# An embedding tower on Trainium2: table loads over 128 partitions, one-hot products in every second unit, another order of TensorE's work, two strips in layer 1

### Which function is being tuned?

```python
def reference(dense_ctx, ids, tbl_0, ..., tbl_31, W_top1, b_top1, W_top2, b_top2, W_top3):
    e = jnp.stack([tbl_0[ids[:, 0]], ..., tbl_31[ids[:, 31]]], axis=1)   # 512 x 32 x 256
    iu, ju = jnp.triu_indices(32, k=1)
    z = jnp.einsum('bnd,bmd->bnm', e, e)[:, iu, ju]                      # 512 x 496
    h = jnp.concatenate([z, dense_ctx], axis=1)                          # 512 x 512
    h = jnp.maximum(h @ W_top1 + b_top1, 0.0)                            # 512 x 512
    h = jnp.maximum(h @ W_top2 + b_top2, 0.0)                            # 512 x 256
    return h @ W_top3                                                    # 512 x 1
```

### Which lines change?

- The loads of a table, their split and the products run over 128 partitions x 8 rows (the 24 rows behind a table's 1,000 are never picked, since the ids are cut to 999; a table is repeated at the end so that the last load stays inside).
- Picks are made in units 2, 4, 6, 8, 10, 12, 14 and 15. Layer 1 of the first batch waits for four of them. SyncE loads the first table ahead of most else, and a later one after every 16 single rows, not 8. The broadcast ids come in two loads.
- The ring of gathered units has 8 places, not 6.
- TensorE transposes parts 0 and 1 of a unit ahead of the product of the unit before, not part 0 alone. VectorE copies picked columns ahead of its wait for the transposes. The copies of dot products are made in two halves, the second one unit later.
- Layer 1 of the batch of 64 samples (unit 29) goes on two strips of TensorE's columns, 64 samples each, with the parts added by a product with two stacked identities; its layers 2 and 3 move to unit 30.

The diff, cut to its core (declarations, the changed slices of the split and of `ident2`, and the halving of `place_dots` are left out):

```diff
 UNITS = SAMPLES // UNIT
 PARTS = FIELDS // JO
 SLOTS = UNIT // STRIPS
-RING = 6
+RING = 8
 HELD = 3
 TABLE_ROWS = 80500
...
 PICKED = (20, 22, 23, 25, 26, 28, 30, 31)
 PICKED_ROWS = 1000
 ROWS_EACH = 8
-TABLE_P = PICKED_ROWS // ROWS_EACH
 ORDER = [f for f in range(FIELDS) if f not in PICKED] + list(PICKED)
 PICKED_UNIT = 16
 PICKED_FROM = UNIT * PICKED_UNIT
 PICKED_N = SAMPLES - PICKED_FROM
-PICK_AT = {u: f for f, u in enumerate((2, 3, 4, 5, 6, 7, 8, 10))}
-PICKS_UNTIL = (7, 8, 8, 8, 8, 8)
+PICK_AT = {u: f for f, u in enumerate((2, 4, 6, 8, 10, 12, 14, 15))}
+PICKS_UNTIL = (4, 8, 8, 8, 8, 8)
 RAW = 3
 SPLIT = 2
 
 SPREADS = [(4 * n, 4) for n in range(7)] + [(28, 2), (30, 1), (31, 1)]
 BATCHES = [(0, 8), (8, 8), (16, 8), (24, 4), (28, 2), (30, 2)]
-STRIPPED = (4, 5)
+STRIPPED = (3, 4, 5)
+
+PLACE_AT = [[k for k, (first, n) in enumerate(SPREADS) if first + n - 1 == u] for u in range(UNITS)]
+PLACE_REST_AT = [[k for k, (first, n) in enumerate(SPREADS) if first + n - (0 if n == 4 else 1) == u]
+                 for u in range(UNITS)]
 SINGLE = [(UNITS - 2, 0)]
 SINGLE_ROWS = len(SINGLE) * P
 AT_ONCE = 8
...
                 if f >= RAW:
                     sp.wait_ge(high_done, f - RAW + 1)
                     sp.wait_ge(low_done, f - RAW + 1)
-                sp.dma_start(raw[0:TABLE_P, f % RAW, :, :], picked_tables[f]).then_inc(raw_here[f % RAW], 16)
+                sp.dma_start(raw[:, f % RAW, :, :], picked_tables[f]).then_inc(raw_here[f % RAW], 16)
 
             sp.dma_start(ids_sb[:, :], ids).then_inc(ids_here, 16)
             sp.dma_start(slot_row[:, :], slot_rows).then_inc(slot_row_here, 16)
-            sp.dma_start(picked_sb[:, :, :], picked_ids.partition_broadcast(P)).then_inc(picked_here, 16)
+            sp.dma_start(picked_sb[:, 0, :], picked_ids[0, :].partition_broadcast(P)).then_inc(picked_here, 16)
+            load_table(0)
             sp.dma_start(single_sb[:, :], single_ids).then_inc(single_ids_here, 16)
             sp.wait_ge(emb_here[0][1], 16)
             sp.dma_start(dots[0:FIELDS, 0, :], dense_t).then_inc(dense_here, 16)
-            for f in range(RAW):
+            sp.dma_start(picked_sb[:, 1:, :], picked_ids[1:, :].partition_broadcast(P)).then_inc(picked_rest_here, 16)
+            for f in range(1, RAW):
                 load_table(f)
             for j in range(JO):
                 sp.dma_start(w1[:, j, :], w1_in[:, j, :]).then_inc(w1_here, 16)
...
             sp.wait_ge(single_ready, 1)
             held = [sp.alloc_register(f"row{r}") for r in range(AT_ONCE)]
             for i in range(0, SINGLE_ROWS, AT_ONCE):
-                if i // AT_ONCE + RAW < len(PICKED):
-                    load_table(i // AT_ONCE + RAW)
+                if i % (2 * AT_ONCE) == 0 and i // (2 * AT_ONCE) + RAW < len(PICKED):
+                    load_table(i // (2 * AT_ONCE) + RAW)
                 sp.reg_load(held, single_rows[0:1, i:i + AT_ONCE])
                 for r, row in enumerate(held):
                     slot, p = divmod(i + r, P)
...
             split_table(0)
             for u in range(UNITS):
+                if u == 29:
+                    take_part(3)
                 take_embT(u)
                 if u in PICK_AT:
-                    if PICK_AT[u] + 1 < len(PICKED):
-                        split_table(PICK_AT[u] + 1)
                     take_pick(PICK_AT[u])
+                if u == 30:
+                    clip_h2(3)
+                    take_y(3)
+                for k in PLACE_AT[u]:
+                    place_dots(k, 0)
+                if u in PICK_AT and PICK_AT[u] + 1 < len(PICKED):
+                    split_table(PICK_AT[u] + 1)
                 if u in (9, 17, 25):
                     clip_h2(u // 8 - 1)
                     take_y(u // 8 - 1)
-                if u == 29:
-                    clip_h2(3)
-                    take_y(3)
-                for k, (first, n) in enumerate(SPREADS):
-                    if first + n - 1 == u:
-                        place_dots(k)
+                for k in PLACE_REST_AT[u]:
+                    place_dots(k, 1)
                 if u in (8, 16, 24):
                     clip_h1(u // 8 - 1)
-                if u == 28:
+                if u == 29:
                     clip_h1(3)
                 if u == 30:
                     take_part(4)
-                    clip_h1(4)
+            clip_h1(4)
             clip_h2(4)
             take_part(5)
             take_y(4)
...
             def take_embT(u):
-                dve.wait_ge(transposed, u + 1)
                 if u >= HELD:
                     dve.wait_ge(gram_done, u - HELD + 1)
-                last = evict(dve.tensor_copy, u, 0)
                 if u >= PICKED_UNIT:
+                    dve.wait_ge(pick_dve, len(PICKED))
+                    dve.wait_ge(pick_act, len(PICKED))
                     at = UNIT * (u - PICKED_UNIT)
-                    last = dve.tensor_copy(embT[:, u % HELD, :, :, FIELDS - len(PICKED):],
-                                           pickedT[:, :, at:at + UNIT, :])
-                last.then_inc(embT_dve, 1)
+                    dve.tensor_copy(embT[:, u % HELD, :, :, FIELDS - len(PICKED):],
+                                    pickedT[:, :, at:at + UNIT, :])
+                dve.wait_ge(transposed, u + 1)
+                evict(dve.tensor_copy, u, 0).then_inc(embT_dve, 1)
 
             def split_table(f):
 
                 if f >= SPLIT:
                     dve.wait_ge(pick_done, CHUNKS * (f - SPLIT + 1))
                 dve.wait_ge(high_done, f + 1)
-                at = slice(0, TABLE_P)
-                dve.tensor_tensor(low[at, f % SPLIT, :, :], raw[at, f % RAW, :, :],
-                                  high[at, f % SPLIT, :, :].bitcast(fp32), ALU.subtract).then_inc(low_done, 1)
+                dve.tensor_tensor(low[:, f % SPLIT, :, :], raw[:, f % RAW, :, :],
+                                  high[:, f % SPLIT, :, :].bitcast(fp32), ALU.subtract).then_inc(low_done, 1)
 
             def one_hots(f):
 
+                dve.wait_ge(picked_here if f == 0 else picked_rest_here, 16)
                 if f >= 1:
                     dve.wait_ge(pick_done, CHUNKS * f)
                 for s in range(ROWS_EACH):
-                    dve.tensor_scalar(onehot[0:TABLE_P, s, :], picked_sb[0:TABLE_P, f, :],
-                                      float(PICKED_ROWS - 1), slot_row[0:TABLE_P, s:s + 1],
+                    dve.tensor_scalar(onehot[:, s, :], picked_sb[:, f, :],
+                                      float(PICKED_ROWS - 1), slot_row[:, s:s + 1],
                                       ALU.min, ALU.is_equal).then_inc(onehot_done, 1)
...
                                   ALU.add, ALU.max).then_inc(h2_dve, 1)
 
             dve.wait_ge(slot_row_here, 16)
-            dve.wait_ge(picked_here, 16)
             one_hots(0)
             split_table(0)
             for u in range(UNITS):
+                if u == 29:
+                    take_part(3)
                 take_embT(u)
                 if u in PICK_AT:
                     take_pick(PICK_AT[u])
-                    if PICK_AT[u] + 1 < len(PICKED):
+                if u == 30:
+                    clip_h2(3)
+                for k in PLACE_AT[u]:
+                    place_dots(k, 2)
+                if u in PICK_AT and PICK_AT[u] + 1 < len(PICKED):
+                    one_hots(PICK_AT[u] + 1)
+                    if u + 1 in PICK_AT:
                         split_table(PICK_AT[u] + 1)
-                        one_hots(PICK_AT[u] + 1)
+                if u - 1 in PICK_AT and u not in PICK_AT and PICK_AT[u - 1] + 1 < len(PICKED):
+                    split_table(PICK_AT[u - 1] + 1)
                 if u in (9, 17, 25):
                     clip_h2(u // 8 - 1)
-                if u == 29:
-                    clip_h2(3)
-                for k, (first, n) in enumerate(SPREADS):
-                    if first + n - 1 == u:
-                        place_dots(k)
+                for k in PLACE_REST_AT[u]:
+                    place_dots(k, 3)
                 if u in (8, 16, 24):
                     clip_h1(u // 8 - 1)
-                if u == 28:
+                if u == 29:
                     clip_h1(3)
                 if u == 30:
                     take_part(4)
-                    clip_h1(4)
+            clip_h1(4)
             clip_h2(4)
             take_part(5)
             clip_h1(5)
...
                     if c == 0:
                         pe.wait_ge(onehot_done, ROWS_EACH * f + s + 1)
                     for n, part in enumerate((high, low)):
-                        last = pe.matmul(pick_ps(c), part[0:TABLE_P, f % SPLIT, s, P * c:P * (c + 1)],
-                                         onehot[0:TABLE_P, s, :],
+                        last = pe.matmul(pick_ps(c), part[:, f % SPLIT, s, P * c:P * (c + 1)],
+                                         onehot[:, s, :],
                                          start=(s == 0 and n == 0), stop=(s == ROWS_EACH - 1 and n == 1))
```

(61 more changed lines are left out.)

### Where does the old version spend its time?

One profiled execution on the slowest core, in us unless ns is written; L12 is line 12 of the kernel. 1 busy time (PEld: TensorE's weight loads), 2 busy tenths in 40 slices (PEclk: granted clock), 3 DMA queues, 4 the chain that ended last, 5 costly groups with the idle time before them and its releaser, 6 DMA issues.

```text
span 253.6 us, 7110 instructions
## 1 busy us (share of the span) xinstructions
PE 170.9 (67%) x2984; PEld 154.2 (61%) x2984; DVE 93.9 (37%) x239; ACT 64.7 (26%) x159; POOL 115.3 (45%) x116
## 2 busy tenths in 40 slices
PE   0310296838009679296999576985869974999786
PEld 0200286838009568296988465974659954998575
DVE  1600418275044756386113424036250224002651
ACT  0002314150032240603023423024140224001642
POOL 4777878786101754423057777167775130000000
PEclk9999998867756887977999797998555998555797
DMA  5676676955433544513033333123333020000000
GB/s 188 174 211 207 199 226 185 255 172 193 156 126 125 165 145 136 154 64 86 7 88 82 112 98 111 50 65 107 106 106 106 0 65 3 3 0 0 3 4 0
DMA packets 8867, 27.14 MB, mean 107 GB/s; under 512 B 2714, under 2 KB 2971, under 8 KB 7708
## 3 DMA queue, kind: packets, MB, share of 16 engines
q0 software_dynamic: 5328, 14.56, 20.3%
q1 hardware_dynamic: 3076, 12.14, 14.3%
q10 hardware_dynamic: 432, 0.00, 0.1%
HBM read 26.69 MB, written 0.00 MB: 105 GB/s over the span
## 4 chain that ended last, share of the span: by engine, by line
PE 42%; DMA 23%; SPq 15%; DVE 12%; issue 4%; ACT 3%; POOL 0%; ACTq 0%; DVEq 0%
DMA raw<-in_tables 21%; PE mlp_ps L538 16%; SPq L228 13%; PE gram_ps L499 9%; PE embT_ps L482 6%; DVE dots L196 4%; PE mlp_ps L577 4%; DVE embT L203 3%; PE mlp_ps L516 3%; ACT high L281 2%; DVE embT L386 1%; DVE low L396 1%; DMA emb<-in_tables,rows 1%; SPq L229 1%; PE embT_ps L577 1%
## 5 line engine op out<-in xcount | busy, mean ns | idle before, releaser
L258 POOL DMA_INDIRECT emb<-in_tables,rows x111 | 114.8, 1034 | 89.1 <-PE embT_ps L482 57.7
L516 PE MATMUL mlp_ps<-onehot,high 125*128 125x256 f32 x128 | 41.1, 346 | 29.4 <-DVE onehot L404 29.4
L499 PE MATMUL gram_ps<-embT 128*32 128x32 f32 x2048 | 29.5, 214 | 34.6 <-DVE embT L203 18.0
L482 PE MATMUL embT_ps<-ident,emb 128*128 128x128 f32 x222 | 42.4, 333 | 13.9 <-DMA emb<-in_tables,rows 13.8
L499 PEld LDWEIGHTS gram_ps<-embT 128*32 128x32 f32 x2048 | 25.2, 124 | 43.3 <-DVE embT L203 20.1
L516 PEld LDWEIGHTS mlp_ps<-onehot,high 125*128 125x128 f32 x128 | 30.6, 239 | 30.4 <-DVE low L396 29.9
L538 PE MATMUL mlp_ps<-dots,w 128*128 128x128 f32 (+1 forms) x256 | 41.2, 341 | 2.2 <-ACT pickedT L209 2.2
L538 PEld LDWEIGHTS mlp_ps<-dots,w 128*128 128x128 f32 x256 | 40.5, 255 | 2.5 <-issue 2.3
L482 PEld LDWEIGHTS embT_ps<-ident,emb 128*128 128x128 f32 x222 | 31.4, 171 | 17.0 <-issue 8.5
L203 ACT ACTIVATE embT<-embT_ps 128x512 f32<-128x512 f32 (+1 forms) x32 | 17.4, 544 | 89.7 <-PE embT_ps L482 89.6
L516 PE MATMUL mlp_ps<-onehot,low 125*128 125x256 f32 x128 | 38.5, 326 | 0.0
(11 more groups left out here) (42 smaller groups left out, 47.6 us busy)
## 6 DMA issues: line engine op xcount, KB each, us to landing
raw<-in_tables SPq DMA_DIRECT2D x8, 1000.0 KB
w<-in_w SPq DMA_DIRECT2D x8, 256.0 KB, 19.1
emb_single<-in_tables SPq DMA_DIRECT2D x128, 1.0 KB
emb<-in_tables,rows POOLq DMA_INDIRECT x111, 6.3
picked_sb<-in_picked_ids SPq DMA_DIRECT2D x1, 1024.0 KB, 5.3
w<-in_w SPq DMA_DIRECT2D x1, 512.0 KB
ids_sb<-in_ids SPq DMA_DIRECT2D x1, 68.0 KB, 2.0
dots<-in_dense_t SPq DMA_DIRECT2D x1, 64.0 KB, 1.8
```

The source lines that it names most:

```text
L258: pool.indirect_dma_start(emb[:, u % RING, g, :], None, tables, bass.IndirectOffsetOnAxis(rows[:, g, u:u + 1], 0),).then_inc(emb_here[u % ...
L482: last = pe.transpose(embT_ps[u % 2][c][:, g, :], src[:, P * c:P * (c + 1)], ident[:, :])
L499: last = pe.matmul(gram_ps[k % 2][FIELDS * t:FIELDS * (t + 1), slot, :], e, e, start=(c == 0), stop=(c == CHUNKS - 1))
L516: last = pe.matmul(pick_ps(c), part[0:TABLE_P, f % SPLIT, s, P * c:P * (c + 1)], onehot[0:TABLE_P, s, :], start=(s == 0 and n == 0), stop= ...
```

### What were the times without the change?

| what | value |
|---|---|
| median of 3 runs | 253.05 us |
| profiled execution: its own time, and the span in the profile | 255.44 us, 253.6 us |
| mean granted TensorE clock over the span | 0.82 |
| TensorE (matmul) busy | 170.9 us (67%) |
| GpSimd busy, 111 gathers | 115.3 us (45%) |
| VectorE, ScalarE busy | 93.9 us (37%), 64.7 us (26%) |
| first gather issued | 3.38 us |
| gather, median from issue to landing | 6.3 us |
| share of the chain that ended last in the loads of `raw` | 21.4% |
| granted clock from 220 to 236 us, with TensorE busy 15.92 of 16.00 us | 0.50 |
| granted clock from 145 to 170, 170 to 195, 195 to 220, 236 to 253.6 us | 0.93, 0.62, 0.84, 0.89 |

### What did the forecast say?

With table loads off the path, GpSimd's gathers bound units 0 to 15 and TensorE the rest: 115 us to unit 17's layer 1, plus 97.4, minus 9 for strips and 6 for hidden copies, gives 197 us, range 184 to 214.

### Faster or slower?

Change in run time: -8.4%.

The changed kernel takes 231.61 us (median of 4 runs, 229.95 to 232.63) where the kernel before took 253.01 in the same comparison. The ratio is 0.916, with a 95% interval of 0.909 to 0.923: faster, but by 21 us and not by the 56 that were forecast.

The account below looks back on a forecast made before the run.

Parts of the forecast that it names:

- Table loads bound the kernel before, and 128 partitions cure it: First half: table loads, one 28.92 us on the chain, would take some 5 to 8 us each and leave the path.
- GpSimd's gathers then bound units 0 to 15, so unit 17 comes at 115: Units 0 to 15: 64 gathers take 80 us, eight meetings with table splits 15; second layer 1 at 115, before 156.2.
- The new order inside units 17 to 28 saves 6 us: Behind unit 17: copies partly hidden between transposes and products, some 0.4 us in each of 14 units, 6 less.
- Strips for 64 samples save 9 us: Layer 1 of 64 samples: 13.85 us at a clock near half becomes 5 as strips with gathering, 9 less.
- TensorE held at half clock by denser work, the way to a slower kernel: Behind unit 17: 97 us at mean clock near 0.77 would become 150, the kernel 258 us; chance of slower 0.015.

### Why was the prediction right in direction and wrong in size?

The forecast was 197 us (184 to 214) and the changed kernel took 231.6. It put layer 1 of the second batch (in unit 17) at 115 us and 82 us behind that; measured were 139.6 and 90.5, in a profiled span of 230.0. The gain of 21 us comes mainly from loading the tables over 128 partitions. What it fell short by comes mainly from TensorE and VectorE running in turn in units 2 to 15, which the forecast had not priced.

1. **Table loads bound the kernel before, and 128 partitions cure it: right, and the main cause of the gain.** With only the loads widened in the kernel before, the time fell from 253.0 to 222.2 us; with only the loads put back to 125 partitions, the changed kernel rose from 231.6 to 244.1. A load took 25 to 29 us on the chain with 125 partitions and 6.7 us (median) with 128. That few DMA engines carry the narrow load is inferred from these times; no row counts them. The Trainium skill, "DMA: Bandwidth & Descriptors", section "Why a DMA increments its semaphore by 16 and not by 1", states that a load issued in this way uses the largest number of engines up to 16 that divides the slowest dimension of both its sides; by that rule 125 partitions make 5 engines and 128 make 16, and the times would differ by a factor of 3.2, an estimate. The trace agrees in direction, with factors on either side: issued at 2.17 us, the first table had landed by 18.84 us over 125 partitions and by 9.93 over 128, a factor of 2.1, and 25.72 us on the chain against the median of 6.7 is 3.8.

2. **GpSimd's gathers then bound units 0 to 15, so unit 17 comes at 115: wrong, and the larger part of the error (24.6 us).** The gathers were ahead of the forecast: the last of unit 15 was issued at 87.6 us and not at 98, and GpSimd's 23.7 us of waits for TensorE all came later, from 94 us on. TensorE and VectorE ran in turn: one-hots, copies and the split, 6.8 us, then the product, 6.9 us. There is one buffer of one-hots, and the changed order puts the split behind one-hots and copies. The forecast had priced the gathers, and these turns at nothing. With a second buffer and the next table made ready while the product runs, unit 17's layer 1 came at 114.8 us and the kernel took 208.2 us. That this is the forecast's 115 is partly luck, as the gathers did not set it there either: TensorE's last wait for one ended at 57.5 us, they were done with unit 15 at 92 us, and over the 46.5 us between the layers 1 of the first two batches TensorE was busy for 41.7.

3. **The new order inside units 17 to 28 saves 6 us: nearly right in size.** From the second layer 1 to that of 64 samples it took 54.9 us (194.4 - 139.5) instead of 59.0 (215.2 - 156.2), 4.1 less; in the five other kernels with the new order it took 50.9 to 54.7. Hiding copies, the reason given, can account for about half of the 4.1: TensorE's idle time there fell from 11.9 to 9.9 us. The rest is that the same matmuls were busy for 45.0 us and not 47.1, at granted clocks of 0.85 and 0.90 where they had 0.74 and 0.86.

4. **Strips for 64 samples save 9 us: right as a price, wrong for the tail.** Without them, the last stretch took 44.7 us instead of 35.6, so there they are worth 9.1; the medians of the two kernels differ by 6.4. But the stretch shrank only by 2.8 against before, since the change had also moved the clips of layer 1 behind the copies of the dot products on VectorE and ScalarE. Layer 2 waited 2.40 and 2.14 us for them, and behind the first of these waits the granted clock was 0.50. The prediction had kept the old tail and taken the strips off. With the clips put first, the stretch took 25.7 us and the kernel 219.2.

5. **TensorE held at half clock by denser work, the way to a slower kernel: did not occur.** The mean granted clock was 0.846 against 0.82. Between the layers 1 of the first and the second batch it was 0.86 with the turns, where TensorE waited more, and 0.97 where the table was made ready beside the product. The forecast's price for this way, 258 us, is also off by its own terms: 115 + 150 - 9 is 256.

Items 2 to 4 are the three stretches of the sum, so 24.6, 1.9 and 6.2 make up the whole distance from 197.4 to the span of 230.0 by construction. The runs are the test: taking away the two causes one at a time gave back 23.4 us (the turns) and 12.4 (the clips behind copies). Both together were not tried.

One result was in no part of the forecast: widening the loads alone (222.2 us) beats the whole change (231.6). The rest of the change is worth 9 us while loads are slow, and costs 9.4 once they are fast. All of that cost lies ahead of unit 17. The changed kernel comes to its second layer 1 17.1 us later than the kernel before with wider loads (139.6 against 122.5), then wins back 3.9 up to the layer 1 of 64 samples and 3.8 in the tail. Spacing the picks out is not to blame: with them back in units 2 to 8 and 10 the changed kernel took 237.6 us. There TensorE waited 27.6 us for VectorE's split ahead of the products. Where the wider loads alone were put into the kernel before, which makes the split first, it waited 12.3 us, for the first one-hots. These two kernels differ in more than that order, so how much of the 17.1 us is due to it alone was not measured.

### What carries over to other kernels?

When a change takes a slow transfer off the path, price what comes next by its loop of waits, not by one engine's sum: find the one buffer or the place in program order that makes two engines take turns, and add their times there. Try the load over 128 partitions, and not 125, before reordering work to hide it; here the reorder turned into a cost of 9.4 us afterwards. Put the small step that TensorE waits for ahead of the copies that it does not wait for, above all in the tail, where that was worth 12.4 us.

### What did the runs show of the hardware that was not expected?

A short wait of TensorE went with a loss about as long again behind it. With 4.5 us of waits gone from the tail, it was 8.7 us shorter behind the layer 1 of 64 samples. Behind the first wait (2.40 us, with TensorE busy for about half of the 4.7 us ahead of its end) the granted clock was 0.50, the lower of the two levels (1.2 GHz), from 204 to 210 us, and layer 2 took 3.68 us. Without the wait the clock there was 1.00 (2.4 GHz) and layer 2 took 2.00. The Trainium skill, "TensorE: Matmul & The Clock Gate", section "HAM oscillation — how this bites in real kernels", states of a kernel whose groups of matmuls are parted by waits for DMA that the wait throttles the engine, so that the next group starts slow; the waits of its example are longer than these. The trace agrees for the first wait, which is one for ScalarE, but not for the second: behind its 2.14 us, layer 2 of the batch of 32 took 1.97 us, and 1.99 without it. A slow layer 2 also occurs with no wait ahead of it, 3.51 us for 64 samples in the kernel before. So the 8.7 us are what the order of the clips was worth here, and not a price for every wait.
